# Edges in falling order of destination: node update inside the first layer, per-tile counts for every edge group, and all products with counts after the first layer

**Trace summary.** How to read it: one execution, slowest core, us unless ns; L and a number is a source line. 1 busy time by engine, 2 the same in 40 slices (tenths; PEclk the granted TensorE clock), 3 DMA queues, 4 the chain that set the end, 5 groups by cost and what they waited for, 6 DMA issues and landing times.

```text
span 2516.0 us, 47111 instructions
## 1 busy us (share of the span) xinstructions
PE 1905.1 (76%) x12959; PEld 1411.6 (56%) x12960; DVE 1390.7 (55%) x3973; ACT 820.1 (33%) x1325; POOL 1799.8 (72%) x1881
## 2 busy tenths in 40 slices
PE   2668776667687777777878878787867762999998
PEld 2556555555455555455555545454555652788887
DVE  7755556566576667666666667676622235222223
ACT  1223233333343334445555556565611112000001
POOL 3777777777777777777777777777777753777761
PEclk9776777877777778889889898898976555999997
DMA  3332223223334342434344353535433225677772
GB/s 111 89 82 74 62 76 114 73 84 104 101 86 126 114 123 65 133 108 156 115 149 126 115 175 117 177 114 177 133 109 75 57 73 166 232 296 266 289 283 48
DMA packets 179467, 325.39 MB, mean 129 GB/s; under 512 B 90570, under 2 KB 137080, under 8 KB 173052
## 3 DMA queue, kind: packets, MB, share of 16 engines
q1 hardware_dynamic: 117470, 150.02, 18.5%
q0 software_dynamic: 58368, 96.32, 15.2%
q10 hardware_dynamic: 3456, 77.07, 7.9%
HBM read 216.01 MB, written 107.24 MB: 128 GB/s over the span
## 4 chain that ended last, share of the span: by engine, by line
POOL 57%; issue 21%; PE 16%; DVE 3%; DMA 2%; POOLq 1%; ACT 0%; DVEq 0%; SPq 0%; ACTq 0%
POOL gat L583 57%; PE hid_ps L914 11%; PE agg_ps L787 2%; DMA idx<-src_ids 1%; PE w_ps L926 1%; PE node_ps L847 1%; DMA gat<-node_table,idx 1%; PE node_ps L961 0%; DVE stat L983 0%; DVE h_all L1005 0%; PE w_ps L961 0%; DVE stat L994 0%; DVE h_all L987 0%; DVE xc L1293 0%; DMA parts_rows<-dst_flat 0%
## 5 line engine op out<-in xcount | busy, mean ns | idle before, releaser
L583 POOL DMA_INDIRECT gat<-node_table,idx x1824 | 1746.0, 957 | 581.8 <-issue 549.2
L827 PE MATMUL w_ps<-w2t_sb,arena 97*128 97x96 f32 x3136 | 539.5, 331 | 432.3 <-DVE arena L1217 428.4
L827 PEld LDWEIGHTS w_ps<-w2t_sb,arena 97*128 97x128 f32 x3136 | 512.8, 243 | 505.1 <-DVE arena L1217 401.0
L1242 DVE TENSOR_SCALAR h_all<-iota,num_now 128x343 f16<-128x343 f16 (+4 forms) x1312 | 539.0, 411 | 23.6 <-PE node_ps L839 4.0
L1217 DVE TENSOR_TENSOR arena<-w_ps,gat 128x768 f32<-128x768 f32 x196 | 187.0, 954 | 645.7 <-DMA gat<-node_table,idx 637.7
L787 PEld LDWEIGHTS agg_ps<-parts,arena 128*96 128x96 f32 x3136 | 351.9, 195 | 82.2 <-issue 74.3
L787 PE MATMUL agg_ps<-parts,arena 128*96 128x96 f32 x3136 | 365.3, 280 | 22.1 <-issue 14.2
L1244 DVE TENSOR_SCALAR h_all<-iota,num_now 128x128 f16<-128x128 f16 (+1 forms) x1312 | 372.1, 284 | 0.0
L839 PE MATMUL count_ps<-h_all 128*128 128x343 f16 (+4 forms) x976 | 286.6, 380 | 22.9 <-ACT acc L685 17.3
L632 ACT ACTIVATE arena<-hid_ps 96x1024 f32<-96x1024 f32 x196 | 199.3, 1017 | 288.2 <-PE hid_ps L818 286.0
L839 PE MATMUL node_ps<-h_all 128*128 128x343 f16 (+4 forms) x976 | 276.4, 369 | 15.2 <-ACT acc L685 7.7
(11 more groups left out here) (141 smaller groups left out, 1317.4 us busy)
## 6 DMA issues: line engine op xcount, KB each, us to landing
counts_dram<-parts_rows ACTq DMA_DIRECT2D x12, 3136.0 KB
counts_dram<-acc ACTq DMA_DIRECT2D x12, 3136.0 KB
gat<-node_table,idx POOLq DMA_INDIRECT x1824
arena<-counts_dram SPq DMA_DIRECT2D x8, 3136.0 KB, 11.4
acc<-counts_dram SPq DMA_DIRECT2D x8, 3136.0 KB, 11.2
h_all<-counts_dram SPq DMA_DIRECT2D x8, 3136.0 KB
edge_parts<-arena SPq DMA_DIRECT2D x196, 108.0 KB
arena<-edge_parts SPq DMA_DIRECT2D x392, 54.0 KB
```

The lines of the kernel that those rows point to most:

```text
L583: pool.indirect_dma_start(gat[s][:, j, :], None, table[layer], bass.IndirectOffsetOnAxis(ap=idx[s][:, j:j + 1], axis=0)).then_inc(gat_in[l ...
L827: last = nc.tensor.matmul(w_ps[:, j, 0:D], hid[:, j * P:(j + 1) * P], w2t_sb[:, :], start=True, stop=True)
L1242: nc.vector.tensor_scalar(key_hot(c % HOTS, j, x), iota16[:, 0:x.keys].rearrange("p (q r) -> p q r", q=Q), now[:, 0, j:j + 1], None, ALU.i ...
```

**Timings so far.**

- median of 3 runs: 2519.28 us (2513.29 to 2520.21)
- the profiled execution: 2518.23 us, its span 2516.0 us
- busy: PE, DVE, ACT, POOL: 1905.1, 1390.7, 820.1, 1799.8 us
- chain that ended last, by engine: POOL 57%, issue 21%, PE 16%, DVE 3%, DMA 2%
- chain, by line: POOL gat L583 57%, PE hid_ps L914 11%, PE agg_ps L787 2%
- gathers (L583): 1824, mean 957 ns, idle before them 581.8 us, of it 549.2 "issue"
- counts stored and loaded: 24 turns of 3136 KB each way

**Reference program.**

```python
def _L0_gnn_ref(x, edge_index, edge_attr, W1, b1, W2, b2, Ws, bs, Wn, bn):
    h = jax.nn.relu(edge_attr @ W1.T + b1)
    w = h @ W2.T + b2
    msg = w * x[src]
    agg = jax.ops.segment_sum(msg, dst, num_segments=x.shape[0])
    return jax.nn.relu(x @ Ws.T + bs + agg @ Wn.T + bn)

def _L1_gnn_ref(x, edge_index, W, b):
    messages = x[src] @ W + b
    out = jax.ops.segment_sum(messages, dst, num_segments=num_nodes)
    deg = jnp.clip(segment_sum(ones, dst), 1.0, None)
    return out / deg[:, None]

h = jnp.maximum(_layernorm(x, axis=-1), 0.0)
x = x + _L0_gnn_ref(h, edge_index, edge_attr_17, ...)
h = jnp.maximum(_layernorm(x, axis=-1), 0.0)
x = x + _L1_gnn_ref(h, edge_index, ...)
```

**Change tried.**

- The edges are padded and reversed by quarter groups of 256 edges, so destinations fall. Node blocks (7 tiles each) 6, 5, ..., 1 thus have all their sums early; each is updated, normalised and split within the first layer, its 12 VectorE and 4 ScalarE steps spread over nine groups. Only block 0 is left for the end.
- All 196 groups are counted, in 34 turns (section lists: groups per turn, turns, parts, nodes per part; before, the third number was the turns per loop body). Up to counted unit 656 (4 units to a group) a group's time holds 4 units, then 6. The second gathers are gone.
- The products of counts and features all lie after the first layer (`EARLY` is 0 throughout). Each turn is done as two jobs: first the 34 jobs of tiles 7 to 48, then the 34 jobs of tiles 0 to 6. Each of the 68 jobs has two chunks, two folds, a selection, a merge and two adds. Four buffers take the loaded counts, and five PSUM banks the products.
- The loops over groups are written out on all engines but GpSimd. The count stages have buffers of their own, which VectorE clears once; the updated features go through DRAM.

```diff
--- before.py
+++ after.py
-LAG = 2
-RING = 3
+FRONT = 32
+LAG = 8
+PACE = 164
+HOT_UNITS = 6
+BANKS = 2
+MOST = 42
...
-SECTIONS = sections((24, 1, 1, 1, 5), (16, 1, 1, 1, 7), (12, 1, 1, 1, 8), (8, 4, 2, 1, 10), (6, 4, 2, 2, 7), (5, 4, 4, 2, 8),
-                    (4, 8, 2, 2, 9), (4, 1, 1, 2, 10))
-CG = SECTIONS[-1].group_end
-CT = SECTIONS[-1].turn_end
-CU = CG * U
-SKIP = CG // S
...
+SECTIONS = sections((3, 8, 2, 10), (4, 2, 2, 10), (4, 3, 2, 9), (4, 6, 2, 8), (5, 3, 2, 7), (5, 1, 2, 6), (6, 3, 2, 6), (6, 1, 1, 10),
+                    (8, 2, 1, 9), (8, 1, 1, 8), (8, 1, 1, 7), (12, 1, 1, 7), (16, 1, 1, 5), (24, 1, 1, 4))
...
+def count_slot(v):
+    return v // U + LAG if v < PACE * U else PACE + LAG + (v - PACE * U) // HOT_UNITS
...
+COUNTED = [[v for v in range(UNITS) if count_slot(v) == i] for i in range(GROUPS)]
+CLOSE = [count_slot(end * U - 1) for end in END]
+FINAL = {6: 16, 5: 32, 4: 52, 3: 72, 2: 96, 1: 124}
+UPDATE = dict(FINAL)
+ORDER = [6, 5, 4, 3, 2, 1, 0]
...
+EARLY = [0] * TURNS
+LATE = [(t, Q, TILES) for t in range(TURNS) if not EARLY[t]] + [(t, 0, TILES - EARLY[t]) for t in range(TURNS) if EARLY[t]] \
+    + [(t, 0, Q) for t in range(TURNS) if not EARLY[t]]
+RING = 4
...
+            def load_counts(r):
+                t, lo, hi = LATE[r]
+                sp.wait_ge(counts_out[t % 2], 16 * (t // 2 + 1))
+                sp.dma_start(ring[r % RING][:, 0:hi - lo, :].rearrange("p t n -> p (t n)"),
+                             counts_dram[t, :, lo * CW:hi * CW]).then_inc(counts_in[r % RING], 16)
...
+            for r in range(RING, len(LATE)):
+                sp.wait_ge(applied, 2 * (EVENTS + r - RING + 1))
+                load_counts(r)
...
-            def gathers(layer, gat, used, first):
-                with pool.Fori(first, STEPS) as it:
-                    for s in range(S):
-                        pool.wait_ge(used[s], after(it, layer * STEPS - 1))
-                        pool.nop(nofuse=True)
-                        pool.wait_ge(idx_in[s], it * 16 + (16 * layer * STEPS + 16))
-                        pool.nop(nofuse=True)
-                        for j in range(J):
-                            pool.indirect_dma_start(gat[s][:, j, :], None, table[layer],
-                                                    bass.IndirectOffsetOnAxis(ap=idx[s][:, j:j + 1], axis=0)).then_inc(gat_in[layer][s], 16)
...
+            def gather(g, s, tiles):
+                for j in tiles:
+                    pool.indirect_dma_start(gat[s][:, j, :], None, table[0],
+                                            bass.IndirectOffsetOnAxis(ap=idx[s][:, j:j + 1], axis=0)).then_inc(gat_in[s], 16)
+            for s in range(S):
+                pool.wait_ge(idx_in[s], 16)
+                gather(s, s, REAL if s == 0 else range(J))
+            with pool.Fori(1, STEPS) as it:
+                for s in range(S):
+                    pool.wait_ge(msg_done, it * S + (s + 1))
+                    pool.nop(nofuse=True)
+                    pool.wait_ge(idx_in[s], it * 16 + 16)
+                    pool.nop(nofuse=True)
+                    gather(it * S + s, s, range(J))
...
-                gathers(1, gat1, agg_done, SKIP)
...
+            for g in range(GROUPS):
+                fills = [(v // U, v % U * SECTION[v // U].parts + n) for v in COUNTED[g] for n in range(SECTION[v // U].parts)]
+                quarter = [fills[len(fills) * n // 4:len(fills) * (n + 1) // 4] for n in range(4)]
                 for half in range(2):
-                    if ahead >= 1:
-                        edge_weights(it + (s + 1) // S, (s + 1) % S, half)
-                    if counts:
-                        count(*counts, half)
-                if ahead >= 2:
-                    hidden(it + (s + 2) // S, (s + 2) % S)
-                if counts:
-                    count(*counts, 2)
-                pe.wait_ge(msg_done[s], after(it))
-                aggregate(it, s, it, msg[s % 2].unsqueeze(2), D, hot32, x_hot32)
-                if counts:
-                    count(*counts, 3)
...
+                for k in UPDATE:
+                    if g == UPDATE[k]:
+                        update_products(some_ps, k, 0, MID)
+                    if g == UPDATE[k] + 1:
+                        update_products(some_ps, k, MID, Q)
+                aggregate(g)
+                for c, n in quarter[3]:
+                    count(c, n)
...
+            def apply(job, bank, counts, tiles, m):
+                lo, hi = tiles
+                for tile in range(lo, hi):
+                    last = nc.tensor.matmul(bank, counts[:, tile - lo, m * P:(m + 1) * P], parts1_rows[:, tile, 0:R * D1],
+                                            start=(tile == lo), stop=(tile == hi - 1))
+                last.then_inc(applied, 1)
...
+            def merge(event, u):
+                pe.wait_ge(selected, event + 1)
+                pe.wait_ge(folded, 2 * event + 2)
+                pe.wait_ge(merge_added, 2 * event) if event > 0 else None
+                for m in range(CHUNKS):
+                    last = nc.tensor.matmul(merge_ps[:, SPAN[m]], folds[u][:, m, :], select[u][:, SPAN[m]], start=True, stop=True)
+                last.then_inc(merged, 1)
...
+            def late_apply(r, m):
+                t, lo, hi = LATE[r]
+                job = 2 * (EVENTS + r) + m
                 if m == 0:
-                    pe.wait_ge(counts_in[j], it * 16 + 16 * (1 - SKIP))
-                pe.wait_ge(folded[m], it * RING + (j + 1 - SKIP * RING))
-                for tile in range(TILES):
-                    last = nc.tensor.matmul(applied_ps[m], ring[j][:, tile, m * P:(m + 1) * P], parts1_rows[:, tile, 0:R * D1],
-                                            start=(tile == 0), stop=(tile == TILES - 1))
-                last.then_inc(applied[m], 1)
-            def merge(it, j):
-                n = it * RING + (j + 1 - SKIP * RING)
-                pe.wait_ge(merge_added, it * (RING * CHUNKS) + (j * CHUNKS + 1 - SKIP * RING * CHUNKS))
-                pe.wait_ge(selected, n)
-                for m in range(CHUNKS):
-                    pe.wait_ge(folded[m], n + 1)
-                for m in range(CHUNKS):
-                    last = nc.tensor.matmul(merge_ps[:, SPAN[m]], folds[j][:, m, :], select[j][:, SPAN[m]], start=True, stop=True)
-                last.then_inc(merged, 1)
+                    pe.wait_ge(counts_in[r % RING], 16 * (r // RING + 1))
+                if lo == 0:
+                    pe.wait_ge(dve_up, BLOCKS * DVE_STEPS)
+                pe.wait_ge(folded, max(2 * EVENTS, job - len(banks) + 1))
+                if r == 0:
+                    pe.wait_ge(relu_done, GROUPS)
+                    pe.wait_ge(count_copied, FILL0[GROUPS])
+                apply(job, banks[(2 * r + m) % len(banks)], ring[r % RING], (lo, hi), m)
+            pe.wait_ge(added, GROUPS)
+            update_products(w_ps, ORDER[-1], 0, Q).then_inc(products_done, 1)
+            for t in EVENT:
+                if CLOSE[t] + 3 >= GROUPS:
+                    merge(EVENT[t], 0)
+            for r in range(len(LATE)):
+                late_apply(r, 0)
+                if r > 0:
+                    merge(EVENTS + r - 1, 1 + (r - 1) % 2)
+                late_apply(r, 1)
+            merge(EVENTS + len(LATE) - 1, 1 + (len(LATE) - 1) % 2)
...
-                def step_of(it, first=False):
-                    for j in range(RING):
-                        apply(it, j, 0)
-                        gathered(it, j, SKIP)
-                        if j > 0:
-                            merge(it, j - 1)
-                        elif not first:
-                            merge(it - 1, RING - 1)
-                        apply(it, j, 1)
-                    gathered(it, RING, SKIP)
...
+                closes = [t for t in range(TURNS) if CLOSE[t] == g]
+                for c, n in copies[:len(copies) // 2]:
+                    evict(c, n)
+                if g + 2 < GROUPS:
+                    relu(g + 2)
+                for c, n in copies[len(copies) // 2:]:
+                    evict(c, n)
+                for t in closes:
+                    keep(t)
+                for n, k in enumerate(ORDER[:-1]):
...
+            def fold(job, u, bank):
+                dve.wait_ge(applied, job + 1)
+                nc.vector.tensor_reduce(folds[u][:, job % CHUNKS, :], bank.rearrange("p (r d) -> p d r", r=R), axis=AX.X,
+                                        op=ALU.add).then_inc(folded, 1)
+            def select_nodes(event, t, u):
+                nc.vector.tensor_copy(node_now[:, :], column_node[:, t * CHUNKS:(t + 1) * CHUNKS]).then_inc(node_copied, 1)
+                dve.wait_ge(node_copied, event + 1)
+                for m in range(CHUNKS):
+                    last = nc.vector.tensor_scalar(select[u][:, SPAN[m]], iota16[:, NEAR[m][0]:NEAR[m][1]], node_now[:, m:m + 1],
+                                                   None, ALU.is_equal)
+                last.then_inc(selected, 1)
```

(220 more changed lines are left out.)

1423 lines of the change are left out of this document (709 added, 714 removed).

**Estimate beforehand.** Gathers were taken to bound the first layer, and PE, which never rests, the products behind it. First layer 2064 + block 0's product 3.5 + long jobs 379 + short jobs 99 + end 31 = 2576 us, range 2545 to 2620 us.

**Outcome.** The edit cost 14.2% of the run time.

The changed kernel takes 2871.89 us (2868.09 to 2887.7), before 2518.4 us: ratio 1.1419, 95% interval 1.1373 to 1.1466, about 353 us slower. The range ended at 2620 us.

The account below looks back on a forecast made before the run.

Parts of the forecast that it names:

- The gathers bound the first layer at 10 us a group, and the added work fits beside them.: First layer: 160 gathers in 200 us set the pace, other engines have room; the layer ends at about 2064 us.
- the upper side of its range: First layer: wide counting jobs make PE or DVE slower than the gathers; the range's upper end is 2620 us.
- 10 us for a longer preparation.: Start of the first layer: longer preparation on DVE ahead of the first counts adds 10 us.
- Only block 0's product stays ahead of the products: After the first layer: the wait for the full update goes, leaving block 0's product, about 3.5 us.
- 34 long jobs of 11.2 us, 34 short ones of 2.9 us, 31 us behind the last sum.: After the first layer: long jobs take 379 us, short ones 99 us, and the end behind the last sum stays 31 us.
- a doubled number: Product stage after the first layer: the number of merges doubles and makes the difference toward 57 us slower.
- The way out to the fast side: Gathers: written-out loops shorten each gap by 0.05 us, giving back 78 us, end near 2498 us; faster had chance 0.05.

**Why the prediction was wrong.**

**The main cause.** The change reorders VectorE's work in the first layer. Each message product now stands behind the wait for TensorE's sum of the group before, the add of that sum and a comparison (before, only the comparison stood ahead of it). TensorE in turn waits for the message before it writes the next edge weights over those that the message reads. So each group has a stretch in which one engine waits for the other. VectorE waited for TensorE's sum 153 times, 417.1 us in all, and in the kernel before 48 times, 76.9 us. TensorE waited for 194 of 196 messages, 569.6 us; before it waited for 136 of them, 430.8 us, but there 141 messages were themselves late because of their gathers, and after the change none was. With the old order put back, and the node numbers for the comparison moved to another PSUM bank, the kernel (below: the kernel with the message first) took 2618.69 us instead of 2871.89 us: 253 of the 353 us. Its VectorE waited for the sum only 36 times, 41.9 us in all. The move to another bank alone gained nothing (2910.28 us). With only the new order put into the kernel before, it went from 2520.44 to 2611.9 us.

A listing of these waits in the changed kernel (engine, line waited for, us in total, times, longest) shows both halves of the loop:

```profile
PE w_ps L910 <- DVE arena L1428: 569.6, 194, 18.1
...
DVE acc L1333 <- PE agg_ps L932: 417.1, 153, 8.2
```

The add of the sums in the first layer of the kernel before, and what its engine sat idle for ahead of it (us, times):

```profile
L1176 DVE TENSOR_TENSOR acc<-acc,agg_ps x196: 232/241/253, 99.1 to 2053.7; 96x96 f32 x196
its engine sat idle before it (us, times) until:
  PE agg_ps L787: 76.9, 48
```

The Trainium skill, "TensorE: Matmul & The Clock Gate", section "Architectural detail: the array is 16× 32×32, not 1× 128×128", calls VectorE's queue a strict first-in first-out one. By that rule a message whose inputs are ready can't pass an add that waits, and the trace agrees: the add of 712.67 us had kept DVE idle for 2.18 us, and the message started only behind it, at 714.38 us.

Point by point:

- *"The gathers bound the first layer at 10 us a group, and the added work fits beside them."* This is the step that failed. The gathers did stay as they are, 0.96 us busy each, but they stopped being the bound: 11.5 us a group from 200 to 1800 us, the layer's end 300 us later. The forecast compared busy times (8.1 and 6.8 us of every 10) with the gathers' pace. Busy times bound a loop only when the engines overlap. Here the work in a group adds to a serial chain, and so its volume had a price after all: the six node updates inside the layer cost 79 us in this order and nothing with the message first. Even with the message first, the step fails for the last 25 groups, most of which count 6 units: they took 11.2 us a group against 10.0 in the kernel before, some 29 us in all, and only 2 of the last 26 messages still waited for a gather. The prediction named a heavy stage only as the upper side of its range, and looked for it in wide jobs rather than in the order.
- *"10 us for a longer preparation."* About right where the order does not hide it. By 200 us the kernel before had made 12 messages, the changed kernel 8, and the changed kernel with the message first 9; two clears of the count stages alone take 5.29 us each on VectorE, behind a preparation over 784 units instead of 656. But with the message first most of this is caught up: its 21st message starts 12 us behind that of the kernel before (294.6 against 282.9 us), and its 171st 13 us behind (1811.7 against 1799.0 us). The first layer of that kernel ends 41 us later than before (2094.2 against 2053.5 us); the other 28 us or so are those of the last 25 groups. This was read from the traces and not tried alone.
- *"Only block 0's product stays ahead of the products."* Right. The first product job starts at 2355.7 us, 2 us after the last sum.
- *"34 long jobs of 11.2 us, 34 short ones of 2.9 us, 31 us behind the last sum."* Right. Long jobs take 11.11 us and short ones 2.87 us, and from the first layer's end to the kernel's it is 518 us against 512.5 forecast. Block 0's product took 1.8 us of the 3.5. This stage is 56 us longer than before: ten more turns and 68 merges instead of 24 (the forecast spoke of a doubled number) outweigh the update and the regathered groups that went away. A stall sits in it too. TensorE stops for 5 us at 2371.7 us because the fold stands behind a DVE step that waits 12.71 us for the store of block 0 (the DMA took 13.68 us beside the loads of counts).
- The way out to the fast side, a shorter gap between gathers, did not come: the gap is still 0.30 us in the timeline.

TensorE's granted clock differed too. From 1000 to 1400 us it was 0.74 in the changed kernel, 0.81 with the message first and 0.89 before. The clock has two levels, 1.2 and 2.4 GHz, and these are means over both. In the changed kernel the sum of a group's messages (`agg_ps`) took 1.52 us at 710.93 us. At 2145.66 us it took 2.77 us, within 100 us at a mean clock of 0.62 in which TensorE rested for 3.4 to 4.2 us ahead of the edge weights of each group. The same page of the Trainium skill, in "What's actually happening", says that the throttled state is the default and activity releases it; the rows of these 100 us agree: between the rests the sums took 2.5 to 2.8 us each.

How much of the 253 us is this effect and how much is the wait itself was not separated. The clock is not all of it, though. Here are the messages from 200 to 1000 us (busy us, number of messages, granted clock, DMA share, GB/s), in the kernel before:

```profile
200.00:600.00 400.00, 38.25 (x40) 0.77 0.31 85
600.00:1000.00 400.00, 38.21 (x40) 0.77 0.35 101
```

and in the changed kernel:

```profile
200.00:600.00 400.00, 32.13 (x34) 0.87 0.46 145
600.00:1000.00 400.00, 32.15 (x34) 0.83 0.42 129
```

In these 800 us the changed kernel had the higher clock and made 68 messages where the kernel before made 80. The same shows when only the new order is put into the kernel before: from 1400 to 1800 us it made 36 messages at a granted clock of 0.92, the kernel before 40 at 0.90.

**What to carry to other kernels.**

When a loop is rewritten, compare the order of instructions on each engine with the old one, and ask for each wait what stands behind it. What another engine needs next should be issued ahead of what waits for that engine. Room on busy times only shows what fits if the engines overlap; check it with the list of what each engine waited for. A bound by gathers shows as waits for gathers (141 of 196 messages here); a serial loop shows as two engines that wait for each other (194 and 153 times for 196 groups) and never for a gather. One engine's waits alone do not tell: TensorE also waited for 136 messages where the gathers were the bound. And a stage that is halved into jobs pays its fixed part per job: a short job's 14 matmuls took 1.9 us, the whole job with its folds and merge 2.87 us.

**What the runs showed that was not expected.**

Work put into a loop may be free or not by the order alone: the six node updates cost 79 us with the message behind and, within 9 us, nothing with the message first. The granted clock moved the same way, 0.74 against 0.81 from 1000 to 1400 us, though both kernels do the same matmuls for a group (the slower one is 14 groups behind at 1000 us).
